# Expert output finished slot by slot: residual rows added by a transfer in SBUF and scattered to the output

### Which function is being tuned?

```python
x = x + cross_attention(layernorm(x), ctx)        # 16 query heads, 4 key heads, width 128, RMS norm on q and k
h = layernorm(x)                                  # 1792 tokens of 512
logits = h @ router_w                             # 8 experts
expert_idx = argmax(logits, -1)
score = sigmoid(max(logits, -1))
xs = h * score[:, None]
for e in range(8):                                # one expert for each token
    m = (expert_idx == e)[:, None]
    xe = where(m, xs, 0)
    out += where(m, (silu(xe @ gate_w[e]) * (xe @ up_w[e])) @ down_w[e], 0)
shared = (silu(h @ shared_gate_w) * (h @ shared_up_w)) @ shared_down_w
return x + out + shared
```

### What was edited?

Each row scattered to `xs_rows` is 16 elements longer and carries TOK minus its token number behind its 512 values; the padding rows are zero there, so they read back as token 1792, an extra zero row of `x2_rows`. GpSimd makes the token numbers of each slot from the loaded block. When a slot's result is in `y_out` (now two buffers), GpSimd issues a gather from `x2_rows` that adds into `y_out` in SBUF, waits for it, and issues a scatter of the finished rows to the output, in which rows beyond the last token are dropped. `y_rows`, the gathers at the end, the additions on VectorE and the stores of the tiles are gone. The loads of experts 3 to 7 move from GpSimd's queue to SyncE's, and the loads of the blocks from slot 2 on from SyncE's queue to ScalarE's. The diff is cut to its core; left out are semaphore declarations.

```diff
-GATHERS = 4
+ROW = H + 16
...
+        left = sb("left", [128, NT])
+        token_i = sb("token_i", [128, SLOTS], I32)
...
-        y_out = sb("y_out", [128, H], F32, c_phase)
+        y_out = [sb(f"y_out{p}", [128, H], F32, c_phase) for p in range(2)]
         emid_sb = sb("emid_sb", [128, F], F32, c_phase)
-        block_in = [sb(f"block_in{p}", [128, H], F32, c_phase) for p in range(2)]
+        block_in = [sb(f"block_in{p}", [128, H + 1], F32, c_phase) for p in range(2)]
...
-        base = sb("base", [128, NT, H], F32, d_phase)
-        gathered = sb("gathered", [128, NT, H], F32, d_phase)
...
-        xs_out = [sb(f"xs_out{p}", [128, H], F32, b2_phase) for p in range(2)]
+        xs_out = [sb(f"xs_out{p}", [128, ROW], F32, b2_phase) for p in range(2)]
...
-        xs_dram = nc.dram_tensor("xs_rows", [SLOTS * 128, H], F32, kind="Internal").ap()
-        x2_dram = nc.dram_tensor("x2_rows", [TOK, H], F32, kind="Internal").ap()
-        y_dram = nc.dram_tensor("y_rows", [SLOTS * 128, H], F32, kind="Internal").ap()
+        xs_dram = nc.dram_tensor("xs_rows", [SLOTS * 128, ROW], F32, kind="Internal").ap()
+        x2_dram = nc.dram_tensor("x2_rows", [TOK + 1, H], F32, kind="Internal").ap()
...
-            def load_base():
-                sp.wait_ge(x2_stored, 16 * NT)
-                sp.wait_ge(y_made, SLOTS - 4 + 1)
-                for i in range(0, NT, GATHERS):
-                    end = min(NT, i + GATHERS)
-                    sp.dma_start(base[:, i:end, :], x2_dram.rearrange("(t p) n -> p t n", p=128)[:, i:end, :]).then_inc(base_loaded[i // GATHERS], 16)
-
-            def block(j, p, first, last):
-                if isinstance(j, int) and j == SLOTS - 3:
-                    load_base()
-                if not (isinstance(j, int) and j + 2 >= SLOTS):
-                    sp.wait_ge(e_turned, j + 1)
-                    load_block(sp, j + 2, p)
-                if not first:
-                    store_y(j - 1)
-
-            def store_y(j):
-                sp.wait_ge(y_made, j + 2)
-                sp.dma_start(rows(y_dram, j), y_out[:]).then_inc(y_stored, 16)
-            steps(sp, SLOTS, block)
-            store_y(SLOTS - 1)
-            sp.wait_ge(y_made, SLOTS + 1)
-            for i in range(NT):
-                sp.wait_ge(final_made, i + 1)
-                sp.dma_start(rows(out.rearrange("b s h -> (b s) h"), i), gathered[:, i, :]).then_inc(out_stored, 16)
-            sp.wait_ge(out_stored, 16 * NT)
+            for e in range(EARLY):
+                sp.wait_ge(expert_loaded[e], 48)
+                sp.sem_inc(experts_held, 1)
+                sp.sem_inc(downs_held, 1)
+            sp.wait_ge(x2_stored, 16 * NT)
+            sp.wait_ge(shared_out, NT)
+            for e in range(EARLY, E):
+                if e == HELD:
+                    slots = sp.value_load(count_i[0:1, 1, 0:1], min_val=0, max_val=NT)
+                    wait_apart(sp, sp_passed, chunk_lo, 3 * KC * slots - KC + LO_FROM)
+                for n in range(2):
+                    load_expert(sp, e, [n])
+                    sp.wait_ge(expert_loaded[e], 16 * (n + 1))
+                sp.sem_inc(experts_held, 1)
+                if e == HELD:
+                    wait_apart(sp, sp_passed, chunk_lo, 3 * KC * slots + 2 * KC + LO_FROM)
+                load_expert(sp, e, [2])
+                sp.wait_ge(expert_loaded[e], 48)
+                sp.sem_inc(downs_held, 1)
+            sp.wait_ge(y_stored, 16 * SLOTS)
 
         def load_expert(eng, e, matrices=range(3)):
             for n in matrices:
                 eng.dma_start(expert_sb[:, held_at(e), n], expert_w[n][e].rearrange("(c p) n -> p c n", p=128)).then_inc(expert_loaded[e], 16)
 
-        def load_block(sp, j, p):
-            sp.dma_start(block_in[p][:], rows(xs_dram, j)).then_inc(block_loaded[p], 16)
+        def load_block(eng, j, p):
+            eng.dma_start(block_in[p][:], rows(xs_dram, j)[:, 0:H + 1]).then_inc(block_loaded[p], 16)
...
-            for e in range(EARLY):
-                pool.wait_ge(expert_loaded[e], 48)
-                pool.sem_inc(experts_held, 1)
-                pool.sem_inc(downs_held, 1)
+
+            def token_of_rows(j):
+                pool.wait_ge(block_loaded[j % 2], through(j, j % 2))
+                nc.gpsimd.tensor_scalar(token_i[:, j:j + 1], block_in[j % 2][:, H:H + 1], -1.0, float(TOK),
+                                        ALU.mult, ALU.add).then_inc(token_made, 1)
+
+            def finish_rows(j):
+                pool.wait_ge(token_made, j + 1)
+                pool.wait_ge(y_made, j + 2)
+                nc.gpsimd.indirect_dma_start(out=y_out[j % 2][:], out_offset=None, in_=x2_dram[:, :],
+                                             in_offset=bass.IndirectOffsetOnAxis(ap=token_i[:, j:j + 1], axis=0),
+                                             compute_op=ALU.add).then_inc(y_based, 16)
+                pool.wait_ge(y_based, 16 * (j + 1))
+                nc.gpsimd.indirect_dma_start(out=out.rearrange("b s h -> (b s) h"),
+                                             out_offset=bass.IndirectOffsetOnAxis(ap=token_i[:, j:j + 1], axis=0),
+                                             in_=y_out[j % 2][:], in_offset=None,
+                                             bounds_check=TOK - 1, oob_is_err=False).then_inc(y_stored, 16)
             pool.wait_ge(x2_stored, 16 * NT)
-            pool.wait_ge(shared_out, NT)
-            for p in range(2):
-                pool.wait_ge(xs_stored[p], 8 * NT)
-            for e in range(EARLY, E):
-                if e == HELD:
-
-
-                    slots = pool.value_load(count_i[0:1, 1, 0:1], min_val=0, max_val=NT)
-                    wait_apart(pool, pool_passed, chunk_lo, 3 * KC * slots - KC + LO_FROM)
-                for n in range(2):
-                    load_expert(pool, e, [n])
-                    pool.wait_ge(expert_loaded[e], 16 * (n + 1))
-                pool.sem_inc(experts_held, 1)
-                if e == HELD:
-                    wait_apart(pool, pool_passed, chunk_lo, 3 * KC * slots + 2 * KC + LO_FROM)
-                load_expert(pool, e, [2])
-                pool.wait_ge(expert_loaded[e], 48)
-                pool.sem_inc(downs_held, 1)
-            pool.wait_ge(y_made, SLOTS + 1)
-            pool.wait_ge(y_stored, 16 * SLOTS)
-            for i in range(NT):
-                nc.gpsimd.indirect_dma_start(out=gathered[:, i, :], out_offset=None, in_=y_dram[:, :],
-                                             in_offset=bass.IndirectOffsetOnAxis(ap=place_i[:, i:i + 1], axis=0)).then_inc(rows_gathered[i // GATHERS], 16)
+            pool.wait_ge(none_zeroed, 16)
+            for j in range(SLOTS):
+                token_of_rows(j)
+                if j > 2:
+                    finish_rows(j - 3)
+            for j in range(SLOTS - 3, SLOTS):
+                finish_rows(j)
...
+            nc.gpsimd.iota(left[:], pattern=[[-128, NT]], base=TOK, channel_multiplier=-1, allow_small_or_imprecise_dtypes=True).then_inc(tables, 1)
+            pool.wait_ge(tables, 6)
...
-            def out_y(j):
+            def out_y(j, p):
                 if isinstance(j, int) and j == SLOTS - 1:
                     act.wait_ge(chunk_used, 3 * KC * SLOTS)
                 else:
                     act.wait_ge(chunk_used, chunks_through(j + 1, 3 * KC - 1))
-                wait(act, y_stored, 16 * j)
-                nc.scalar.copy(y_out[:], o_ps[:]).then_inc(y_made, 1)
+                wait(act, y_stored, 16 * (j - 1))
+                nc.scalar.copy(y_out[p][:], o_ps[:]).then_inc(y_made, 1)
+
+            def next_block(j, p):
+                act.wait_ge(token_made, j - 1)
+                load_block(act, j, p)
             gate_high(0, place_of_slot(act, 0))
             places_now = Places(act)
             block_high(0)
+            next_block(2, 0)
...
+                    if not (isinstance(j, int) and j + 3 >= SLOTS):
+                        next_block(j + 3, 1 - p)
...
-                    out_y(j - 1)
+                    out_y(j - 1, 1 - p)
             steps(act, SLOTS, block)
             down_high(SLOTS, SLOTS - 1, place_of_slot(act, SLOTS - 1))
-            out_y(SLOTS - 1)
+            out_y(SLOTS - 1, (SLOTS - 1) % 2)
...
-                nc.vector.tensor_scalar(xs_out[p][:], h_in[p][:], column(score, i), None, ALU.mult).then_inc(xs_made, 1)
+                nc.vector.tensor_copy(xs_out[p][:, H:ROW], column(left, i).broadcast_to([128, ROW - H])).then_inc(left_copied, 1)
+                nc.vector.tensor_scalar(xs_out[p][:, 0:H], h_in[p][:], column(score, i), None, ALU.mult).then_inc(xs_made, 1)
...
-                dve.wait_ge(base_loaded[i // GATHERS], 16)
-                dve.wait_ge(rows_gathered[i // GATHERS], 16 * min(GATHERS, NT - i // GATHERS * GATHERS))
-                nc.vector.tensor_tensor(gathered[:, i, :], base[:, i, :], gathered[:, i, :], ALU.add).then_inc(final_made, 1)
...
```

(26 more changed lines are left out.)

### What does the profiler show before the change?

How to read it: one execution, slowest core, us unless ns; L and a number is a source line. 1 busy time by engine, 2 the same in 40 slices (tenths; PEclk the granted TensorE clock), 3 DMA queues, 4 the chain that set the end, 5 groups by cost and what they waited for, 6 DMA issues and landing times.

```text
span 1576.8 us, 24462 instructions
## 1 busy us (share of the span) xinstructions
PE 1416.9 (90%) x6927; PEld 1172.3 (74%) x6927; DVE 1055.5 (67%) x2465; ACT 801.6 (51%) x2269; POOL 292.9 (19%) x267
## 2 busy tenths in 40 slices
PE   4899999899999899899999997999987998999991
PEld 2678778778778778778778776788875886777770
DVE  4677777777777777777777776533344333999993
ACT  4356456555456456456456565212122222899980
POOL 2222222222222222222222211000000101110003
PEclk9999999999999999999999998899987998999996
DMA  7006101101101101101101004544554223662135
GB/s 239 27 24 172 43 25 38 39 24 37 38 24 37 38 24 37 38 24 37 38 24 37 18 26 143 151 122 138 151 169 182 96 83 127 205 212 82 53 134 200
DMA packets 113635, 132.35 MB, mean 84 GB/s; under 512 B 38437, under 2 KB 77973, under 8 KB 112914
## 3 DMA queue, kind: packets, MB, share of 16 engines
q1 hardware_dynamic: 104050, 102.01, 20.7%
q0 software_dynamic: 6320, 23.07, 4.4%
q10 hardware_dynamic: 3168, 6.29, 1.1%
HBM read 90.98 MB, written 40.37 MB: 83 GB/s over the span
## 4 chain that ended last, share of the span: by engine, by line
PE 78%; DVE 9%; issue 6%; ACT 2%; DMA 2%; POOL 1%; ACTq 1%; DVEq 0%; SPq 0%; POOLq 0%
PE score_ps L277 10%; PE score_ps L279 10%; PE score_ps L278 10%; PE pT_ps L1260 7%; PE k_ps L277 5%; PE k_ps L278 5%; PE k_ps L279 5%; PE o_ps L277 4%; PE qv_ps L277 3%; PE o_ps L279 3%; PE qv_ps L279 3%; PE o_ps L278 3%; PE qv_ps L278 3%; DVE probs L1190 2%; PE turn_ps L1358 2%
## 5 line engine op out<-in xcount | busy, mean ns | idle before, releaser
L1069 ACT ACTIVATE probs<-probs,small 112x375 f32<-112x375 f32 x256 | 152.8, 599 | 83.7 <-DVE small L1163 83.7
L1014 POOL TENSOR_TENSOR small<-small,minus_half 112x4 f32<-112x4 f32 x64 | 82.4, 1287 | 579.8 <-DVE small L1173 579.8
L1159 DVE CUSTOM_DVE_ANT_0 probs<-score_ps,mask_sb 112x375 f32<-112x375 f32 x256 | 134.8, 545 | 74.3 <-PE score_ps L279 73.5
L1099 ACT CAST pT_hi<-pT_ps 125x448 fp32r<-125x448 f32 x192 | 98.0, 538 | 148.1 <-PE pT_ps L1260 147.3
L386 DVE TENSOR_TENSOR chunk_lo<-expert_sb,chunk_hi 128x512 fp32r<-128x512 f32 x252 | 159.0, 684 | 19.0 <-ACT chunk_hi L381 18.9
L381 ACT CAST chunk_hi<-expert_sb 128x512 fp32r x252 | 145.2, 620 | 27.2 <-issue 9.4
L1190 DVE TENSOR_SCALAR probs<-probs,small 112x375 f32<-112x375 f32 x256 | 149.3, 625 | 4.5
L1228 DVE TENSOR_TENSOR pT_lo<-pT_ps,pT_hi 125x448 fp32r<-125x448 f32 x192 | 115.0, 619 | 32.0 <-ACT pT_hi L1099 32.0
L1260 PEld LDWEIGHTS pT_ps<-ident,probs 112*125 112x125 f32 x768 | 116.2, 219 | 22.2 <-issue 8.1
L1260 PE MATMUL pT_ps<-ident,probs 112*125 112x112 f32 x768 | 125.5, 307 | 6.7 <-DVE probs L1190 5.0
L277 PE MATMUL qv_ps<-wq_hi,xT_hi 128*112 128x512 f32 x256 | 113.5, 443 | 0.0
(11 more groups left out here) (195 smaller groups left out, 3641.2 us busy)
## 6 DMA issues: line engine op xcount, KB each, us to landing
attended<-o_sb SPq DMA_DIRECT2D x64, 224.0 KB, 2.4
at_raw<-attended SPq DMA_DIRECT2D x14, 1024.0 KB, 6.0
ctx_raw<-ctxT SPq DMA_DIRECT2D x16, 750.0 KB, 4.2
xs_rows<-zeros SPq DMA_DIRECT2D x1, 5376.0 KB, 22.6
block_in<-xs_rows SPq DMA_DIRECT2D x21, 256.0 KB, 3.0
y_rows<-y_out SPq DMA_DIRECT2D x21, 256.0 KB, 2.0
expert_sb<-expert_gate POOLq DMA_DIRECT2D x5, 1024.0 KB, 5.8
expert_sb<-expert_up POOLq DMA_DIRECT2D x5, 1024.0 KB, 6.7
```

The lines of the kernel that those rows point to most:

```text
L1069: nc.scalar.activation(probs[:, h, :], probs[:, h, :], ACT.Exp, bias=neg_top[:, h:h + 1], accum_out=total[:, h:h + 1]).then_inc(exped, 1)
L1099: nc.scalar.copy(pT_part[0][:, t, :], pT_ps[(3 * g + t) % 2][0:TK, 0:G * S]).then_inc(pT_hi, 1)
L1159: nc.vector.tensor_tensor_reduce(probs[:, h, :], score_ps[h % 2][0:S, 0:SE], mask_sb[:], 1.0, LOWEST, ALU.add, ALU.max, top[:, h:h + 1]).t ...
```

### What were the times without the change?

| | us |
|---|---|
| median of three runs | 1578.01 |
| span of the profiled execution | 1576.8 |
| first loads of expert blocks are issued | 1325.89 |
| last copy of an expert result out of PSUM ends | 1546.4 |
| PE busy over the span | 1416.9 (90%) |
| ACT busy over the span | 801.6 (51%) |

### What did the forecast say?

Through the expert slots TensorE bounds the kernel, ScalarE and VectorE close behind. From 1578.0 us, 20.1 saved behind the last slot and 3.1 added in the slots give 1561.0 us, range 1554 to 1571.

### Faster or slower?

New time over old: 1.0055, so slower.

The changed kernel takes 1586.99 us, the median of nine runs (1580.82 to 1592.63), against 1578.01 us before (1575.41 to 1580.79). The ratio is 1.0055 with a 95% interval of 1.0037 to 1.0073: 9 us slower, where 17 us faster was forecast.

What follows compares the result with a forecast made beforehand.

Steps and rivals of the forecast that it cites:

- The step that failed: Expert loads moved to SyncE, longer rows and one more small VectorE copy lie under TensorE's work, adding no time.
- The end of the kernel: Behind the last copy: issue 1.0 us, adding gather 4, issue 1.3, scatter 3, closing 1; 10.3 us, 20.1 less.
- One reading of the prediction: In the trace before the change, the last of fourteen gathers is issued at 1564.42 us and lands 6.20 us later.
- The slots: ScalarE issues block loads before the gate chunks; about half of each 0.34 us issue, in 18 slots, adds 3 us.
- The strongest way to slower: Adding gather of 9 us or more takes GpSimd's chain past the 9.7 us slot period; at 12 us, near 1660 us.

### Why was the prediction wrong?

The prediction was 17 us faster: 20.1 us saved behind the last slot, 3.1 us lost in the slots, nothing elsewhere. Measured were 9 us slower. The main cause is none of these terms. It is the zeroing, during the attention, of the padded DRAM buffer that takes the rows sorted by expert. The change made its rows longer and cut the zeroing into 504-byte pieces. It landed in 44.7 us instead of 22.6 and held SyncE until 163.7 us; the store of the attention's output, next on SyncE's queue, landed right behind it at 173.7 us instead of 152.1, and ScalarE, VectorE and TensorE stood 17 us for that. With the same zeroing cut into 512-byte pieces and nothing else altered the changed kernel took 1566.63 us, 0.9912 of the kernel before (0.9878 to 0.9947), and with 576-byte pieces 1567.37 us. The 504-byte pieces are therefore worth 20 us between these medians (1586.99 and 1566.63), 23 us between the ratios (1.0055 and 0.9912), each taken beside its own runs of the kernel before. The wait itself is 17.3 us of it. In the same trace about 2 us more go right after it: the work from that output to the next took 12.8 us (granted clock 0.75 from 174 to 187 us, after the stand), where before the change it took 11.1 us (granted clock 1.00 from 156 to 167 us, with TensorE busy throughout).

- **The step that failed** is the sentence that put the longer rows, with the move of the expert loads and the extra copy on VectorE, under TensorE's work, at no cost. Up to the slots the rest of it did stay hidden: from the issue of the zeroing to the first block load it is 1199.5 us with the 512-byte pieces and 1196.2 with the 576-byte ones, against 1197.4 before the change. The zeroing of the same buffer did not stay hidden (1216.6 us with the 504-byte pieces), and I had not priced it: the diff showed the piece going from 128 to 126 elements and a second store right behind it, and I passed over both, since the transfer is needed only over 1000 us later. It was off the path by its data and on it by the store that is issued behind it. The next transfer on SyncE is the store of the attention's only output buffer, due 15 us after the zeroing is issued. Before, the zeroing landed 7 us after that store was due; the store was held 4.3 us, landed at 152.1 us, and ScalarE wanted the buffer only at 156.1. With the 504-byte pieces the zeroing landed at 173.5 us, 29 us after the store was due, and ScalarE had wanted the buffer since 156.5. Whether the store would have passed the zeroing on another engine's queue wasn't tried.
- **Not the one-row store.** The change also adds a 2 KB store of one zero row right behind the zeroing. The profile puts a hold of SyncE of 32.7 us on it, but it is only the instruction that stood first in the line. Issued ahead of the zeroing it took 0.35 us, the attention store was held 23.25 us in its place, and the kernel took 1590.97 us. Added to the kernel before, behind its 512-byte pieces, it was held 17.57 us and the kernel took 1579.09 us, no change (0.9978 to 1.0007).
- **The end of the kernel**, where the prediction left one gather that adds the residual rows and one scatter behind the last copy, was right in mechanism: the stretch from the end of the last copy of an expert result fell from 30.4 to 12.3 us, where 10.3 was forecast. The adding gather took 4.76 us with its issue, where I had 5.0. The missing 2 us are 0.8 us in which GpSimd was still at the scatter of the slot before, and 6.7 us from the gather's landing to the end where I had 5.3. One reading of the prediction was off and changed no term: 1564.42 us is the issue of the thirteenth plain gather, and the fourteenth, whose 6.20 us hold its issue too, starts at 1565.72. The Trainium skill, "DMA: Bandwidth & Descriptors", section "SWDGE vs HWDGE vs iDMA", says that adding during a transfer can be done only from GpSimd; here GpSimd issues both transfers of every slot in turn, which is the 0.8 us; no run here tried another engine.
- **The slots** were right in cause and undersized: the prediction had them grow because ScalarE now issues the loads of the expert blocks. That issue cost 4.7 us from the first to the last copy of y (192.6 to 197.3 us) and about 1 us before the first, against 3.1 forecast. I let half of the 0.34 us issue through. The gap ahead of the gate chunks grew by more than the issue, from 0.34 to 0.90 us in the slots compared, and of these 0.56 us some 0.24 us a slot came through. What beside the issue fills the gap isn't shown; a wait for the block's token numbers comes with it. With the loads issued by GpSimd the first to the last copy took 191.5 us.
- **The strongest way to slower** named in the prediction, an adding gather of 9 us or more that would make GpSimd the bound of a slot, did not come. Between 1440 and 1530 us GpSimd waited for that gather 36.9 us in nine slots, 4.1 us each, and then 21.2 us for ScalarE's next results. So the kernel was slower, but the way named for it was not the one.
- **With the zeroing mended**, in pieces of 512 bytes, the forecast is missed by 6 us, 1566.6 for 1561. In the profiled executions the span fell by 10.4 us (1576.8 to 1566.4) instead of 17.0; of the 6.6 between them 2.0 lie in the end, 2.5 in the slots and 2.1 in a first block load at 1327.96 us instead of 1325.89.

The Trainium skill, "DMA: Bandwidth & Descriptors", section "Specifications", gives 512 bytes as the least size for full rate and says that a smaller one is written by read-modify-write. The 504-byte pieces are slow in this trace too, 44.7 us against 22.6; how they are written it doesn't show. But 528 bytes, above that size, took 36.7 us, and 576 took 23.7, so by the measurement, which decides, the size alone is not what counts.

### What carries over to other kernels?

When a buffer's row length changes, look at every transfer that touches the buffer, its initialisation included, and at how each is cut into pieces: choose pieces whose length and start are multiples of 64 bytes, even if that takes another number of partitions. A transfer that nobody waits for still stands ahead of the next one on its queue; ask what is due next on that queue, when it is due, and when it must have landed. And where the profile puts a long time on a small transfer, read the instruction ahead of it before blaming it. On an engine that the slots already nearly fill, one DMA issue of 0.36 us per slot cost 0.24 to 0.29 us of time per slot, so issue from an engine with room.

### What did the runs show of the hardware?

- Stores to DRAM of the same 5,544 KB from SBUF landed in 44.7 us as 504-byte pieces, 36.7 us as 528, 25.4 us as 512 and 23.7 us as 576. What sorts them is the start of the pieces, at multiples of 8, 16, 512 and 64 bytes. Start and length go together in all four, so these runs don't tell one from the other; multiples of 32 bytes weren't tried, and the 512-byte case also used 112 partitions instead of 128. The number of pieces differs too (11,264, 10,752, 11,088 and 9,856 in the same order), but 11,088 of 512 bytes landed sooner than 10,752 of 528.
- The issue of a 2 KB store took 0.35 us with no long transfer ahead of it on its queue, and 17.57, 17.48, 20.21, 26.40 and 32.70 us behind zeroings that landed in 22.3, 23.7, 25.4, 36.7 and 44.7 us. I had expected the hold to end about 10 us before the landing every time; it ended 3 us before it for the 22.3 us one and 10 us before it for the 44.7 us one.
- The 224 KB store issued next on the same queue landed 0.2 to 1.0 us behind the zeroing in seven kernels, whether it or a 2 KB store ahead of it was the one that was held: 8.1 us after the start of its issue before the change, 10.0 us after it with the 504-byte pieces, 32.1 us with the 2 KB store moved ahead. The median over all such stores of the changed kernel is 2.4 us.
- An indirect gather of 256 KB that adds into SBUF took 5.2 us from issue to landing in the median of the 21 slots and 4.8 us for the last two. Its issue kept GpSimd 1.6 to 2.0 us, where the kernel before issued a plain gather in 1.0 us.
